# One ring of seven PSUM banks for every step of an attention layer, with the order string made anew

## Chip, cores and metric

One Trainium2 chip, all eight cores. The metric is the device time of the slowest core in microseconds (us); lower is better.

## What is computed

One layer on 4096 tokens of width 256 in fp32: attention with 16 heads of width 16 under a causal mask, and then a token-mixing feed-forward block, each with a layer norm ahead and a residual behind.

```python
q, k, v = (norm(x) @ w.T for w in (wq, wk, wv))            # 16 heads of 16
scores = einsum('bhqd,bhkd->bhqk', qh, kh) / sqrt(16)
attn = softmax(where(causal, scores, -10000.0))
x = x + einsum('bhqk,bhkd->bhqd', attn, vh).merged @ wo.T
n = norm(x); prev = n shifted by one token
r = sigmoid((mu_r * n + (1 - mu_r) * prev) @ W_r.T)
kk = square(relu((mu_k * n + (1 - mu_k) * prev) @ W_k.T))
x = x + r * (kk @ W_v.T)
```

## The kernel before

Every core holds the keys and values of all 4096 tokens and works on its own queries: eight runs of 63 rows spread over the sequence and a short one of 17 (the "mini" run), so that the causal work is even. The runs are taken in four ranges R (two runs each), the heads in four groups g; a pair (R, g) is a unit, and there are 16 of them in the order of `UNITS`.

A unit goes through these steps:

- `max` (320 in all, L1073 to L1101): TensorE scores one run against 512 keys for the heads of one half e of the array's rows and puts the result into one PSUM bank (L1091, two matmuls, for e = 0 on rows 0 to 63, for e = 1 on rows 64 to 127). VectorE reduces the bank to a row maximum (L876; the narrow remainders of a range at L874).
- `negmax` (L883 on VectorE, L646 to L653 on GpSimd) makes the negated maxima of the unit into fp16 parts, `turn_max` turns them on TensorE (L1104), ScalarE copies them out (L718), and `m_load` has SyncE place them among the queries (L566, L568).
- `score` (164 in all, L997): TensorE scores a block of up to four key blocks against the queries once more, keys on the partitions, into a pair of neighbouring banks, one for each e. ScalarE takes the exponential of the pair at once (L733) into one of six slots of `probs`. A score may be split into `half` and `score`, so that the half on one side of the array's rows runs beside a maximum on the other.
- `pv` (80 in all, L1161): TensorE multiplies the two scores of a block with the values into the eighth bank, `ctx_ps`.

Beside the units run the projections of the keys and queries (`project`, L1053, with a high half by ScalarE at L705 and a low half by VectorE at L858), the values (`value`, L1073, copied out at L699), the loads of x and the weights (L514 to L532), the bands of keys and queries that SyncE places (L476), and the output tail for each range (`ctx_turn` L1177, `back` L1188, `attn`, `gate`, `down` L1209, `turn2` L1218, `up` L1228; on VectorE L891 to L946).

The order is written out by hand: `ORDER` is a string with one letter for each step, which takes the next step of the stream with that letter ("m" for the maxima with `negmax`, `turn_max` and `m_load`, "s" for the halves and scores, "p" for `pv`, "f" for the output tail, "k", "q", "v", "l" for keys, queries, values, loads). All five engines walk the same plan, each picking its own instructions, so a wait on one engine holds back whatever the plan has behind it on that engine. In the stream "m" the steps `negmax`, `turn_max` and `m_load` of a unit stand ahead of the next unit's maxima.

The seven banks are dealt out in three ways. Up to the first score all steps take turns on seven banks. From there to the last `ctx_out`, scores own banks 0 to 3 as two pairs, score s taking pair s % 2, and everything else shares a ring of three banks, 4 to 6. Behind the last `ctx_out` all seven go round again. On TensorE, `own_bank` waits for the reader of the bank's last user, and `score_buffer_free` waits for the exponential of the score two back:

```python
def score_buffer_free(score):
    R, g, b, h = score
    s = score_unit[score]
    if s >= 2:
        pe.wait_ge(probs_ready, s - 1)
```

## Time and profile before

| | |
|---|---|
| time, median of 3 runs | 329.65 us (327.25 to 330.44) |
| profiled execution, its own time | 326.41 us |
| its span on the slowest core (core 2) | 324.7 us |
| spans of the eight cores | 321.3 to 324.7 us |
| TensorE busy (matmul) | 305.3 us, 94% |
| VectorE busy | 246.0 us, 76% |
| ScalarE busy | 217.5 us, 67% |
| GpSimd busy | 63.1 us, 19% |

Busy time is the time in which an engine had an instruction under way; matmuls overlap each other, and the end of each is modelled. A group of a line gives its instructions, their busy time together, the mean of one, and the idle time ahead of them with what ended it. All times in the profile are us from the start of the span on the core that took longest. In the timeline a bracket behind a row is the idle time of that engine ahead of it and what ended it.

### The profile page before, as it was taken

What the parts mean: (1) busy time and instruction counts of PE and PEld (TensorE: products, weight loads), DVE (VectorE), ACT (ScalarE), POOL (GpSimd) and SP (SyncE); (2) the same over time, 40 slices, a digit from 0 to 9 for tenths busy, and PEclk for the clock granted to TensorE, in tenths of its full rate; (3) what the DMA queues carried; (4) which work ended last, traced back from release to release, by engine and by line L of the source; (5) the groups of instructions that cost most, each with busy time, mean ns of one, the idle gap of its engine ahead of it and who ended that gap; (6) DMA issues with size and microseconds to landing.
All of it is one profiled execution on the core that took longest, in us unless ns stands there. A gap on an engine that the chain in (4) does not pass through costs nothing.

```text
span 324.7 us, 15200 instructions; the slowest of 8 cores (321.3 to 324.7 us)
## 1 busy us (share of the span) xinstructions
PE 305.3 (94%) x6796; PEld 216.0 (67%) x6796; DVE 246.0 (76%) x538; ACT 217.5 (67%) x317; POOL 63.1 (19%) x195
## 2 busy tenths in 40 slices
PE   8689998999998999999999999999999999999895
PEld 8446675555776775766666666777776677676673
DVE  3697247989885987898969989997998998971022
ACT  1345344433886975775874887888887888889932
POOL 5189104441221011001200201110101102020010
PEclk9799999999999999999989999999999999999999
DMA  5987899956054100001100101000000000000000
GB/s 162 278 196 125 123 166 169 155 88 92 18 141 95 26 29 0 4 18 37 37 18 4 36 4 40 6 5 3 21 4 19 6 4 4 4 4 19 4 2 19
DMA packets 10642, 17.76 MB, mean 55 GB/s; under 512 B 2202, under 2 KB 5226, under 8 KB 10554
## 3 DMA queue, kind: packets, MB, share of 16 engines
q1 hardware_dynamic: 10272, 16.63, 25.2%
q8 instruction: 54, 0.88, 1.1%
q0 software_dynamic: 160, 0.08, 0.2%
q14 instruction: 12, 0.10, 0.1%
q10 hardware_dynamic: 144, 0.07, 0.1%
HBM read 9.02 MB, written 0.53 MB: 29 GB/s over the span
## 4 chain that ended last, share of the span: by engine, by line
PE 51%; DVE 27%; issue 7%; DMA 5%; ACT 5%; POOL 2%; SPq 2%; POOLq 0%; ACTq 0%; DVEq 0%
DVE row_max L876 21%; PE ctx_ps L1161 14%; PE banks L1091 10%; PE banks L997 7%; PE banks L1053 6%; DMA values<-core_x 5%; PE banks L1073 5%; PE banks L1209 3%; ACT probs L733 3%; PE banks L1228 2%; DVE bn L790 1%; SPq L476 1%; PE banks L1037 1%; DVE shared L932 1%; DVE row_max L874 1%
## 5 line engine op out<-in xcount | busy, mean ns | idle before, releaser
L876 DVE TENSOR_REDUCE row_max<-banks 128x1 f32<-128x512 f32 x288 | 179.1, 684 | 24.1 <-PE banks L1091 17.9
L733 ACT ACTIVATE probs<-banks,pow_out 128x1008 f32<-128x1008 f32 (+3 forms) x164 | 161.7, 1035 | 26.2 <-PE banks L997 24.3
L1091 PE MATMUL banks<-keys,queries 59*64 59x512 f16 (+3 forms) x704 | 91.7, 361 | 3.9 <-DVE row_max L876 1.5
L1161 PE MATMUL ctx_ps<-probs,values 128*32 128x126 f32 (+1 forms) x2656 | 82.4, 265 | 1.3 <-issue 1.3
L997 PE MATMUL banks<-queries,keys 59*64 59x126 f16 (+1 forms) x2656 | 76.9, 216 | 1.5 <-ACT probs L733 1.4
L1161 PEld LDWEIGHTS ctx_ps<-probs,values 128*32 128x32 f32 x2656 | 63.2, 110 | 14.7 <-issue 10.9
L997 PEld LDWEIGHTS banks<-queries,keys 59*64 59x64 f16 x2656 | 58.3, 107 | 10.0 <-ACT probs L733 3.5
L1091 PEld LDWEIGHTS banks<-keys,queries 59*64 59x64 f16 x704 | 30.0, 105 | 33.9 <-DVE row_max L876 19.8
L664 POOL TENSOR_SCALAR_AFFINE_SELECT probs<-probs 62x126 f32<-62x126 f32 x64 | 18.8, 293 | 142.3 <-ACT probs L733 142.2
L1073 PE MATMUL banks<-wvT,shared 128*128 128x256 f32 x128 | 33.9, 392 | 0.2 <-DVE row_max L876 0.2
L1053 PE MATMUL banks<-shared,wkT 128*128 128x512 f32 x64 | 30.3, 606 | 2.0 <-ACT shared L688 1.4
L1073 PEld LDWEIGHTS banks<-wvT,shared 128*128 128x128 f32 x128 | 22.5, 190 | 7.2 <-issue 2.8
L705 ACT CAST halves<-banks 128x512 f16<-128x512 f32 x16 | 9.4, 585 | 26.5 <-PE banks L1053 26.5
L699 ACT COPY values<-banks 128x256 f32<-128x256 f32 x32 | 11.9, 375 | 16.4 <-PE banks L1073 13.3
L1053 PEld LDWEIGHTS banks<-shared,wkT 128*128 128x128 f32 x64 | 11.4, 190 | 13.8 <-issue 10.1
L858 DVE TENSOR_TENSOR halves<-banks,halves 128x512 f16<-128x512 f32 x16 | 10.7, 685 | 7.2 <-ACT halves L705 7.2
L790 DVE BATCH_NORM_STATS2 bn<-values 128x6 f32<-128x256 f32 x32 | 11.2, 411 | 5.5 <-DMA values<-core_x 5.5
L646 POOL TENSOR_SCALAR neg_max<-neg_max 128x4 f32<-128x4 f32 (+1 forms) x16 | 3.2, 203 | 61.3 <-DVE neg_max L883 61.3
L891 DVE RECIPROCAL recip<-banks 126x16 f32<-126x16 f32 (+3 forms) x7 | 1.6, 226 | 16.3 <-PE banks L1177 16.3
L616 POOL TENSOR_TENSOR rstd<-var_eps,half_minus 128x4 f32<-128x4 f32 (+1 forms) x10 | 9.6, 968 | 17.9 <-DVE var_eps L850 16.9
L629 POOL TENSOR_SCALAR values<-values,rstd 128x256 f32<-128x256 f32 x28 | 13.0, 481 | 0.7
L1209 PE MATMUL banks<-late,shared 128*126 128x256 f32 (+1 forms) x40 | 11.3, 405 | 0.6 <-DVE row_max L876 0.5
(120 smaller groups left out, 234.6 us busy)
## 6 DMA issues: line engine op xcount, KB each, us to landing
keys<-halves SPq DMA_DIRECT2D x48, 128.0 KB, 4.7
values<-core_x SPq DMA_DIRECT2D x8, 512.0 KB, 12.6
keys<-core_key_rows SPq DMA_DIRECT2D x16, 88.0 KB
shared<-core_xqp SPq DMA_DIRECT2D x1, 640.0 KB, 10.3
queries<-ctx_sb SPq DMA_DIRECT2D x4, 144.0 KB, 4.4
queries<-max_turned SPq DMA_DIRECT2D x32, 1.0 KB
shared<-core_xq SPq DMA_DIRECT2D x4, 126.0 KB
out<-shared SPq DMA_DIRECT2D x4, 126.0 KB
```

Of the source, the lines that this page charges most:

```text
L629: last = nc.gpsimd.tensor_scalar(src[0:p], src[0:p], rstd[0:p, i:i + 1], 1.0, ALU.mult, ALU.mult)
L664: nc.gpsimd.affine_select(own, own, [[0, 2], [1, RC]], ALU.is_ge, 0.0, base=-1, channel_multiplier=-1)\
L699: nc.scalar.copy(dst, bank[:, 0:D].rearrange("p (h d) -> p h d", d=DK)).then_inc(v_ready, 1)
L733: nc.scalar.activation(probs[:, s % PSLOTS, :, 0:w], scores[:, 2 * (s % 2):2 * (s % 2) + 2, 0:w], ACT.Exp, scale=pow_out[:, 5:6]).then_inc ...
L790: last = nc.vector.bn_stats(bn[0:p, i], src)
L876: nc.vector.reduce_max(row_max[:, slot, e, n, c:c + 1], bank, AXX).then_inc(max_done, 1)
L997: last = nc.tensor.matmul(out[head_rows(half, 64), e, at:at + TQ - first], keys_of(g, h, e, P * kb + 64 * half, 64), by_run(queries_of(g, ...
L1053: last = nc.tensor.matmul(bank, wT[name][:, c, P * oc:P * (oc + 1)], xqT[:, c, 0:QM] if which == "q" else xT[:, which, c], start=(c == 0), ...
L1073: last = nc.tensor.matmul(bank[:, 0:D], xT[:, j, c, P * k:P * (k + 1)], wT["wv"][:, c], start=(c == 0), stop=(c == NC - 1))
L1091: last = nc.tensor.matmul(bank[head_rows(x, 64), at:at + w], queries_of(g, x, e, slice(RS * r, RS * (r + 1))), keys_of(g, x, e, T * c, w), ...
L1161: last = nc.tensor.matmul(ctx_ps[32 * i:32 * i + 32, first:TQ], values[:, v0:v0 + 32], probs[:, slots[x], e, at:at + TQ - first], start=(k ...
L1209: last = nc.tensor.matmul(bank[0:p, 0:D], left[:, c, 0:p], late_w[right][:, c], start=(c == 0), stop=(c == NC - 1))
```

## The change

`SCORE_BANKS` and `RING` go; `BANKS` is 7. While the plan is walked once, every step that writes PSUM outside `ctx_ps` takes a bank by one rule, from the first step to the last: `take_banks` picks the bank (for a score: the two neighbouring banks) whose last taking lies furthest back. A score takes its pair at its `half` step. `held_before` keeps the steps that had the banks, and TensorE waits for the reader of each. So a score may now wait for a maximum's reduction (`max_done`) or another step's reader, and a maximum for an exponential (`probs_ready`).

Two waits of `pv` go: where a mask on GpSimd follows the exponential, `pv` waits for the mask alone, and it waits for the values only where its block reaches keys that no range ahead of it has read. The string `ORDER` is replaced as a whole; the streams are as they were.

```diff
-SCORE_BANKS = 4
-RING = 3
+BANKS = 7
...
-    "kkllklqllkklllkkvklvlklqlkqqqkkkkqkkvvkkkkkkkkqlvqvqvqkkkkqqqkkvqvlkvkvvvkvkkvvmkmmmkmlklmlvlkkkvmmm",
+    "lkkkqlklklqlkqllkkkvkqlvkqkkklkvlllkkkvkqvkqkkqvkkkqqkkkkqvvvvklqqlkqkkvvlkkvklkklkvklmmmvvvvvmmmkkv",
...
-    bank_of, before, last_in, early, ring, late = [], [], {}, 0, 0, 0
-        if plan.index(step) < first_score:
-            bank = early % (SCORE_BANKS + RING)
-            early += 1
-        elif plan.index(step) < last_ctx:
-            bank = SCORE_BANKS + ring % RING
-            ring += 1
...
+    bank_of, held_before, last_in, taken_at = {}, {}, [None] * BANKS, [0] * BANKS
+
+    def take_banks(step, at, size):
+
+        first = min(range(BANKS - size + 1), key=lambda b: (max(taken_at[b:b + size]), min(taken_at[b:b + size])))
+        for bank in sorted(range(first, first + size), key=lambda b: -taken_at[b]):
+            if last_in[bank] not in [None] + held_before.setdefault(step, []):
+                held_before[step].append(last_in[bank])
+            last_in[bank], taken_at[bank] = step, at
+        return first
+
+    for at, step in enumerate(plan, 1):
+        if step in unit_of:
+            bank_of[step] = take_banks(step, at, 1)
+        elif step[0] == "half" or step[0] == "score" and ("half",) + step[1:] not in number:
+            bank_of[step[1:]] = take_banks(("score",) + step[1:], at, 2)
...
-            def score_buffer_free(score):
+            def score_banks_free(score):
 
                 R, g, b, h = score
-                s = score_unit[score]
-                if s >= 2:
-
-                    pe.wait_ge(probs_ready, s - 1)
-                else:
-                    for early_step in before_scores[2 * s:2 * s + 2]:
-                        wait_released(pe, early_step)
+                for other in held_before.get(("score",) + score, []):
+                    wait_released(pe, other)
...
-                    pe.wait_ge(probs_ready, score_unit[R, g, b, 1] + 1)
                     if ("score", R, g, b, 1) in masked_through:
+
                         pe.wait_ge(probs_masked, masked_through["score", R, g, b, 1])
+                    else:
+                        pe.wait_ge(probs_ready, score_unit[R, g, b, 1] + 1)
...
-                    if g == 0:
+                    if g == 0 and BLOCKS[R][b][-1][0] >= (BLOCKS[R - 1][-1][-1][0] + 1 if R else 1):
                         pe.wait_ge(v_ready, BLOCKS[R][b][-1][0] + 1)
```

How the order moves is shown at three places. In these rows `banks` is the PSUM tensor, `keys`, `queries`, `probs` and `values` are the operands named above, `wkT` and `wvT` are turned weights, and `shared` holds the turned x. Lines shift by 3 to 12 (L1091 becomes L1079, L997 L985, L1161 L1150, L876 L873, L883 L880, L943 L940).

TensorE, the last steps ahead of the first maximum, before:

```order
L1073 MATMUL banks<-wvT,shared 128x256 [waits lo_mini_ready]
L1073 MATMUL banks<-wvT,shared 128x256
L1037 MATMUL banks<-eye,values 128x128 [waits v_ready,scaled]
L1037 MATMUL banks<-eye,values 128x128 x3
L1037 MATMUL banks<-eye,values 128x128 [waits lo_ready]
L1037 MATMUL banks<-eye,values 128x128 x3
L1073 MATMUL banks<-wvT,shared 128x256 [waits v_ready,xT_ready]
L1073 MATMUL banks<-wvT,shared 128x256
L1073 MATMUL banks<-wvT,shared 128x256 [waits lo_ready]
L1073 MATMUL banks<-wvT,shared 128x256
L1091 MATMUL banks<-keys,queries 64x512 [waits high_placed1,low_placed1,rows_placed_0,rows_placed_1,low_placed0,v_ready,high_placed0,consts_loaded]
```

TensorE, the same place in the changed kernel:

```order
L1025 MATMUL banks<-eye,values 128x128 [waits v_ready,scaled]
L1025 MATMUL banks<-eye,values 128x128 x3
L1025 MATMUL banks<-eye,values 128x128 [waits lo_ready]
L1025 MATMUL banks<-eye,values 128x128 x3
L1061 MATMUL banks<-wvT,shared 128x256 [waits lo_mini_ready]
L1061 MATMUL banks<-wvT,shared 128x256
L1041 MATMUL banks<-shared,wkT 128x512 [waits lo_ready,xT_ready]
L1041 MATMUL banks<-shared,wkT 128x512
L1041 MATMUL banks<-shared,wkT 128x512 [waits lo_ready]
L1041 MATMUL banks<-shared,wkT 128x512
L1079 MATMUL banks<-keys,queries 64x512 [waits high_placed1,low_placed1,rows_placed_0,rows_placed_1,low_placed0,v_ready,high_placed0,consts_loaded]
```

The projection of the fourth chunk of keys (four matmuls at L1041) has moved ahead of the first maximum; counted from the start of the kernel, two `value` steps fewer (8 for 10) stand ahead of it.

TensorE, the last steps of a unit in range 2 ahead of its 16-key remainders, before:

```order
L1091 MATMUL banks<-keys,queries 64x512 [waits max_done]
L1091 MATMUL banks<-keys,queries 64x512
L974 MATMUL banks<-eye_big,tri 64x62 x2
L997 MATMUL banks<-queries,keys 64x126 [waits probs_ready]
L997 MATMUL banks<-queries,keys 64x126 x15
L1091 MATMUL banks<-keys,queries 64x512 [waits max_done]
L1091 MATMUL banks<-keys,queries 64x512
L974 MATMUL banks<-eye_big,tri 64x62 x2
L997 MATMUL banks<-queries,keys 64x126 [waits probs_ready]
L997 MATMUL banks<-queries,keys 64x126 x7
L1091 MATMUL banks<-keys,queries 64x16 [waits max_done]
L1091 MATMUL banks<-keys,queries 64x16
```

TensorE, the same place in the changed kernel:

```order
L985 MATMUL banks<-queries,keys 64x126 [waits probs_ready]
L985 MATMUL banks<-queries,keys 64x126 x15
L1079 MATMUL banks<-keys,queries 64x512 [waits ctx_normed]
L1079 MATMUL banks<-keys,queries 64x512
L968 MATMUL banks<-eye_big,tri 64x62 x2
L1150 MATMUL ctx_ps<-probs,values 32x126 [waits probs_ready]
L1150 MATMUL ctx_ps<-probs,values 32x126 x15
L1079 MATMUL banks<-keys,queries 64x16 [waits probs_ready]
L1079 MATMUL banks<-keys,queries 64x16
L1079 MATMUL banks<-keys,queries 64x16 [waits probs_ready]
L1079 MATMUL banks<-keys,queries 64x16
L985 MATMUL banks<-queries,keys 64x126 [waits max_done]
```

Before, each maximum waits for another maximum and each score for an exponential, and the second score shown is cut in halves around a remainder. In the changed kernel the maxima wait for exponentials (`probs_ready`) or for a turned context (`ctx_normed`), the score at the end waits for a maximum, and the two remainders stand side by side.

VectorE, the end of the last unit of range 1 and the start of range 2, before:

```order
L932 SCALAR_TENSOR_TENSOR shared<-early,mu,shared 128x17 [waits mix_old_ready] x3
L876 TENSOR_REDUCE row_max<-banks 128x1 [waits work_ready] x4
L874 TENSOR_REDUCE row_max<-banks 128x2 [waits work_ready] x2
L883 TENSOR_REDUCE neg_max<-row_max 128x2x2 [waits max_parts_ready,max_done]
L876 TENSOR_REDUCE row_max<-banks 128x1 [waits neg_ready,work_ready]
L876 TENSOR_REDUCE row_max<-banks 128x1 [waits work_ready] x4
L943 SCALAR_TENSOR_TENSOR shared<-shared,banks 17x256 [waits tanh_ready,work_ready]
L946 SCALAR_TENSOR_TENSOR shared<-shared 17x256 [waits y_ready]
```

VectorE, the same place in the changed kernel:

```order
L929 SCALAR_TENSOR_TENSOR shared<-early,mu,shared 128x17 [waits mix_old_ready] x3
L873 TENSOR_REDUCE row_max<-banks 128x1 [waits work_ready]
L871 TENSOR_REDUCE row_max<-banks 128x2 [waits work_ready] x2
L880 TENSOR_REDUCE neg_max<-row_max 128x2x2 [waits max_parts_ready,max_done]
L940 SCALAR_TENSOR_TENSOR shared<-shared,banks 17x256 [waits tanh_ready,work_ready]
L943 SCALAR_TENSOR_TENSOR shared<-shared 17x256 [waits y_ready]
L873 TENSOR_REDUCE row_max<-banks 128x1 [waits neg_ready,work_ready]
L873 TENSOR_REDUCE row_max<-banks 128x1 [waits work_ready] x5
```

The two instructions of the mini run's output (L940, L943) have moved from among the next unit's maxima to the place straight behind the negated maxima.

## Rows read from the trace of the kernel before

**Rows 1.** The page: busy time, share of the span and instructions of each engine.
```profile
PE 305.3 (94%) x6796; PEld 216.0 (67%) x6796; DVE 246.0 (76%) x538; ACT 217.5 (67%) x317; POOL 63.1 (19%) x195
```
**Rows 2.** Stretches: busy us and instructions of each engine, granted clock, DMA share, GB/s.
```profile
57.00:85.00 28.00, 27.18 (x286) 15.67 (x289) 26.32 (x58) 12.01 (x23) 9.11 (x28) 1.00 0.62 97
85.00:150.00 65.00, 62.85 (x1642) 45.24 (x1632) 51.82 (x102) 47.55 (x75) 11.27 (x45) 1.00 0.17 44
150.00:190.00 40.00, 38.12 (x969) 26.12 (x968) 34.36 (x69) 28.89 (x42) 4.13 (x17) 0.96 0.08 24
190.00:291.00 101.00, 98.46 (x2966) 71.95 (x2966) 92.69 (x172) 85.13 (x101) 10.47 (x39) 1.00 0.04 10
291.00:311.00 20.00, 18.62 (x595) 14.09 (x589) 2.61 (x9) 19.14 (x27) 1.75 (x6) 1.00 0.04 11
```
**Rows 3.** Who waited for whom over the span: us in total, times, longest.
```profile
ACT probs L733 <- PE banks L997: 24.3, 56, 1.4
PEld banks L1091 <- DVE row_max L876: 19.8, 72, 0.8
DVE row_max L876 <- PE banks L1091: 17.9, 22, 2.1
```
**Rows 4.** The timeline of three engines at the end of a unit.
```profile
246.85 0.19 DVE L883 TENSOR_REDUCE neg_max<-row_max 128x4 f32<-128x32 f32 x1
247.13 0.19 POOL L646 TENSOR_SCALAR neg_max<-neg_max 128x4 f32<-128x4 f32 x1 [13.04 <-DVE neg_max L883]
247.57 0.22 POOL L653 TENSOR_TENSOR max_parts<-neg_max,max_parts 128x4 f16<-128x4 f32 x1
247.84 0.27 PE L1104 MATMUL banks<-eye_h,max_parts 128*4 128x128 f16 x2
248.05 0.41 PE L1091 MATMUL banks<-keys,queries 59*64 59x512 f16 x2
```
**Rows 5.** VectorE's first maxima behind a unit's end, four of eight such waits.
```profile
104.25 3.17 DVE L876 TENSOR_REDUCE row_max<-banks 128x1 f32<-128x512 f32 x5 [2.06 <-PE banks L1091]
169.72 0.69 DVE L876 TENSOR_REDUCE row_max<-banks 128x1 f32<-128x512 f32 x1 [1.86 <-PE banks L1091]
187.68 3.29 DVE L876 TENSOR_REDUCE row_max<-banks 128x1 f32<-128x512 f32 x5 [1.64 <-PE banks L1091]
269.12 7.46 DVE L876 TENSOR_REDUCE row_max<-banks 128x1 f32<-128x512 f32 x12 [1.42 <-PE banks L1091]
```
**Rows 6.** The longest wait within a unit, TensorE's stop ahead, and a run without waits.
```profile
99.62 1.89 DVE L876 TENSOR_REDUCE row_max<-banks 128x1 f32<-128x512 f32 x3 [1.86 <-PE banks L1091]
98.79 0.31 PE L1161 MATMUL ctx_ps<-probs,values 128*32 128x126 f32 x3 [1.29 <-issue]
251.70 15.57 DVE L876 TENSOR_REDUCE row_max<-banks 128x1 f32<-128x512 f32 x25
```
**Rows 7.** TensorE ahead of the first maximum, and VectorE there and at the sixth load.
```profile
35.65 1.88 PE L1053 MATMUL banks<-shared,wkT 128*128 128x512 f32 x4
43.41 1.89 PE L1073 MATMUL banks<-wvT,shared 128*128 128x256 f32 x8
45.70 0.69 DVE L876 TENSOR_REDUCE row_max<-banks 128x1 f32<-128x512 f32 x1 [4.25 <-PE banks L974]
55.72 1.41 DVE L790 BATCH_NORM_STATS2 bn<-values 128x6 f32<-128x256 f32 x4 [1.42 <-DMA values<-core_x]
```
**Rows 8.** Durations on TensorE and ScalarE: a pv, a score, its exponential, the last neg_max.
```profile
246.24 1.07 PE L1161 MATMUL ctx_ps<-probs,values 128*32 128x126 f32 x32
236.61 0.45 PE L997 MATMUL banks<-queries,keys 59*64 59x126 f16 x16
251.33 1.10 ACT L733 ACTIVATE probs<-banks,pow_out 128x1008 f32<-128x1008 f32 x1 [0.51 <-PE banks L997]
289.07 0.19 DVE L883 TENSOR_REDUCE neg_max<-row_max 128x4 f32<-128x32 f32 x1
```
**Rows 9.** VectorE: a reciprocal at a unit's end, one instruction of an output step.
```profile
247.94 0.26 DVE L891 RECIPROCAL recip<-banks 126x16 f32<-126x16 f32 x1 [0.90 <-PE banks L1177]
...
296.43 0.42 DVE L946 SCALAR_TENSOR_TENSOR shared<-shared 126x256 f32<-126x256 f32 x1
```

105 lines of the change are left out of this document (45 added, 60 removed).

## Prediction

> **What bounds the kernel now.** I read the page first, then a table of stretches, then the waits, and last the timelines of VectorE and TensorE. The page makes TensorE look like the bound, with 94% of the span, and VectorE at 76% like a helper [rows 1]. The table of stretches shows that these are averages over unlike parts [rows 2]. From 57 to 291 us VectorE is busy 26.32 + 51.82 + 34.36 + 92.69 = 205.2 of 234 us; in the longest stretch, 190 to 291, it is busy 92.69 of 101. Behind 291 it has next to nothing to do (2.61 of 20) and ScalarE is full (19.14 of 20).
>
> TensorE's busy time counts matmuls that overlap. A maximum's two matmuls cover 0.41 us and a score's sixteen 0.45, both with a tail that the next work runs beside, while VectorE needs 15.57 / 25 = 0.62 us for each maximum in the run without waits [rows 4, 6, 8]. So TensorE can make maxima faster than VectorE takes them, and its many short stops for row_max, 19.8 us in 72 [rows 3], are mostly TensorE waiting for a VectorE that is busy; taking those away wins nothing.
>
> The end of the kernel is then tied to the end of the maxima: the last neg_max starts at 289.07 [rows 8], and behind it stand the last unit's scores on ScalarE and the last output tile, 324.7 - 289.1 = 35.6 us. Nineteen scores stand behind the last maximum in the old order and nineteen in the new one, with the same number of elements. So the change is worth what it takes from VectorE's idle time ahead of 291 us, 234 - 205.2 = 28.8 us, plus what the beginning and the tail change.
>
> The Trainium skill, Perfetto Trace Analysis, section Identifying the Most-Contended Engine, says that occupancy is a fair measure of closeness to the limit for VectorE but not for TensorE's matmuls. By TensorE's 98.46 of 101 us, 2.5 us could be won between 190 and 291; by VectorE's 92.69, 8.3 us. The rows on durations agree with the rule, and I read the stretch by VectorE.
>
> **Where VectorE's 28.8 us go.** It waits 17.9 us in 22 pieces for the matmuls of a maximum [rows 3]. Going through its timeline, eight of the 22 stand at the first maximum of a unit; they are 1.42, 2.06, 1.08, 1.86, 1.64, 0.71, 1.44 and 1.42, together 11.6 us, four of them in [rows 5]. The other fourteen are 17.9 - 11.6 = 6.3 us, the longest 1.86 [rows 6]. The remaining 10.9 us are waits for ScalarE in projections and output steps, for x, and small ones; no bank is in them.
>
> The waits at a unit's end are a chain: neg_max at 246.85 on VectorE, GpSimd from 247.13 to 247.79, turn_max on TensorE at 247.84, the next maximum at 248.05 with 0.41 us [rows 4]. That is 248.46 - 247.04 = 1.42 us from neg_max's end, which is what the shortest uncovered waits are [rows 5]. The stream "m" puts turn_max ahead of the next maxima before and after, so no free bank lets a maximum past it. Only other work for VectorE in that hole helps.
>
> **The change, part by part.**
>
> Unit ends. In the new order VectorE has the mini run's output (two instructions of 0.42, by the one in [rows 9]) behind the neg_max that was followed by a wait of 1.86, and one such instruction behind the next, followed by 1.64 [rows 5]: 3 x 0.42 = 1.26 us less. One later end loses its two context instructions, which cost a wait of only 0.90 [rows 9]; it becomes up to 1.42, 0.5 more. The 2.06, 1.86 and 1.64 lie above the chain's 1.42 by 1.3 us in all, of which I take a third, 0.4. Term: -1.2, between +0.5 and -2.5.
>
> Supply within a unit. With three banks for maxima and all small work, at most three maxima are ready; three last 3 x 0.62 = 1.9 us, and a pv (1.07 [rows 8]) with a value or output step beside it comes near that. With seven banks by age, I counted on the plan which step held each bank. Of the 320 maxima 120 now take a bank from a score, whose exponential is mostly long done; where a maximum follows a maximum, 49 lie four or five maxima apart, none before. Runs of three and more maxima (halves of scores between them not counted) rise from 12 to 34, and the scores cut in halves fall from 54 to 30. So VectorE's queue is deeper ahead of long steps. Of the 6.3 us, 1.86 came while TensorE itself stood 1.29 us with nothing to wait for [rows 6], which no bank cures. That leaves 4.4. I take -3.5; bounds 0 and -6.3. But 66 maxima still wait for the maximum three back (166 before): with pairs and singles in turn, the rule of age often settles into pairs in banks 1-2 and 5-6 and singles in 0, 3 and 4, which is the old picture. That is why I don't take all.
>
> New waits. Of the 145 score pairs ahead of the last maximum, 83 now wait for a maximum and 30 for the exponential of the score just ahead; before, all waited for the score two back. A score and its exponential take 0.45 + 1.10 = 1.55 us less some overlap [rows 8]. Between such a pair the plan mostly has 1.4 us of TensorE's work, so the typical stop is 0.1 to 0.2 us; queued behind the stopped score are the next maxima, and VectorE feels it only with its queue empty. 30 x 0.15 = 4.5 us of stops, of which I let one in nine reach VectorE: +0.5. Bounds: 0, and +4.5 if all reach it. What ScalarE loses is covered: it is busy 85.13 of 101 us [rows 2].
>
> First maximum. TensorE runs without a break there. Ahead of the first maximum stand the fourth chunk's projection more, two steps of 1.88 = 3.76 us, and two values less, 1.89 us together [rows 7]: it comes 1.9 us later. The same work is gone behind it. VectorE stood 1.42 us for the sixth load of x shortly after, at 55.72 [rows 7], and that covers most. Term: +0.5, between 0 and +1.9. On SyncE's queue, one load of x now goes ahead of the queries' bands and the four late weights ahead of the sixth chunk's bands; the first band wait of a maximum lies behind TensorE's added work, and the sixth chunk is first read in range 2, so I cost both at nothing; if the bands land late, it is inside the +1.9.
>
> Tail. Scores have three pairs in place of two, so TensorE can be further ahead; ScalarE is idle 0.86 of 20 us there [rows 2]. Term: -0.3, between 0 and -0.9.
>
> Waits dropped in pv. The mask follows the exponential, so the wait for the mask contains the other. Zero, on both sides within 0.2.
>
> **Sum.** -1.2 - 3.5 + 0.5 + 0.5 - 0.3 = -4.0 us. The profiled execution took 326.41 us with a span of 324.7: 322.4 after. It lay 1% under the median of the runs shown; taking 4.0 off that median gives 329.65 - 4.0 = **325.6 us**. A measurement of this kernel can tell about 1% (3.3 us) from no change, so the forecast lies just beyond that.
>
> **The rivals.**
>
> A. No change that can be told. The order is still tied by VectorE's own work and the unit ends, and the ring falls back to two pairs and three singles for most of the time. For it: the unit ends hold 11.6 of the 17.9 us, and their chain is untouched; the 25 maxima in a row without a wait came with three banks [rows 6]. Against: fourteen waits within units stand in the trace. Only the unit ends' part comes, -1.2: 328.5 us.
>
> B. Slower. The place is the 30 pairs that take banks of the score just ahead, most of them between 85 and 190 us. TensorE, in order, stops at such a pair until the exponential is done, and the maxima behind it are late for VectorE. If the stop is 0.3 us at each and all of it reaches VectorE, that is +9 us against the -4.0: 334.6 us. It decides from the point where ScalarE's queue is more than one exponential (1.10) deep at the stop, since TensorE's 1.4 us in between covers no more than the score ahead. For it speaks that scores often come two in a row; against it, that ScalarE is idle for 24.3 us waiting for scores [rows 3], so its queue is mostly empty.
>
> C. More than forecast. All 6.3 us within units go, and the unit ends lose 2.5, with the beginning at 0 and the tail at -0.9: 329.65 - 9.7 = 320.0 us.
>
> D. The repeating waits at unit ends are a matter of banks after all, and go too: 11.6 + 3.5, 314.5 us. The chain in rows 4 speaks against it. The Trainium skill, Perfetto Trace Analysis, section Optimization Strategy, says that the same gap repeating on the engine that should be saturated can mean too little PSUM for the next tile; the gaps here repeat, and by that rule this rival would be the likeliest. The row shows GpSimd and turn_max between neg_max and the next maximum, so I give it little.
>
> **How the numbers follow.** Forecast (-2.5 to -6) 0.37, A 0.34, B 0.16, C 0.10, D 0.03. The likeliest's own range is 323.6 to 327.2. One per cent under 329.65 is 326.4, and I put 0.33 of its 0.37 below that and 0.04 above. Faster by over 1%: 0.33 + 0.10 + 0.03 = 0.46. Within 1%: 0.34 + 0.04 = 0.38. Slower: 0.16. The range leaves out D and half of C below and half of B above: 319.0 to 332.5.
>
> **What would show it.** Right: the last neg_max starts 3 to 5 us earlier than 289.07; VectorE's waits for the matmuls of maxima fall from 17.9 to about 13 us, with eight or so waits of 1.4 us at unit ends still there; the first reduction starts near 47.6; the stretch behind the last neg_max stays 35 to 36 us. TensorE's stops for row_max fall, with stops for probs in their place. Wrong: new waits of VectorE behind pairs that wait for probs (rival B), or a last neg_max at 289 again (A), or a tail longer than 36 us, which no term has.

## The result, and the profile after

| | before | after |
|---|---|---|
| time, median | 330.04 us (327.25, 329.65, 330.44, 359.43) | 324.60 us (4 runs, 324.09 to 324.79) |
| ratio, 95% interval | | 0.9859 (0.9823 to 0.9895) |
| profiled execution, its own time | 326.41 us | 324.79 us |
| its span on the slowest core | 324.7 us (core 2) | 323.1 us (core 5) |
| spans of the eight cores | 321.3 to 324.7 us | 320.7 to 323.1 us |
| last neg_max starts, slowest core | 289.07 us | 287.72 us |
| last neg_max starts, median of eight cores | 286.97 us | 286.80 us |

The change makes the kernel 1.4% faster. The forecast was 325.6 us, 1.2% under the median. The two profiled executions lie only 1.6 us apart, since that of before was one of the quicker ones; the traces say where the time went, the ratio says how much it is. In some runs of nearly every kernel cores of a die show a mean granted clock near 0.91 or lower (a mix of TensorE's two levels, 2.4 and 1.2 GHz) and take 15 us longer or more, so spans of experiments are compared below as the median over the cores with a mean granted clock of 0.97 or more in all runs of a kernel. By this measure the kernel before has 324.0 to 325.1 us in the three sets of runs that the experiments were compared in, and the changed one 321.5 (both in its own set and in one of these, where only two waits differ). In the profiled execution of the kernel before the median core took 322.7 us, some 2 us less than it usually does; no trace shows where those 2 us stand.

Stretches of the changed kernel, core 5 (length, then busy us and instructions of each engine, granted clock, DMA share, GB/s):

```profile
0.00:57.00 57.00, 50.37 (x231) 34.15 (x232) 30.17 (x110) 19.72 (x40) 24.81 (x53) 0.91 0.85 160
57.00:85.00 28.00, 25.71 (x229) 14.89 (x229) 25.26 (x59) 11.15 (x22) 9.72 (x34) 1.00 0.81 158
85.00:150.00 65.00, 64.28 (x1697) 45.91 (x1700) 55.28 (x107) 49.70 (x78) 10.85 (x42) 1.00 0.12 29
150.00:190.00 40.00, 39.28 (x1028) 27.03 (x1024) 35.01 (x74) 30.20 (x43) 4.95 (x21) 1.00 0.06 17
190.00:291.00 101.00, 97.57 (x2980) 69.83 (x2978) 92.43 (x175) 85.77 (x104) 10.47 (x39) 1.00 0.05 12
```

VectorE [rows 2] is busier by 3.5 us in 85 to 150 and as busy as before in 190 to 291. Who waited for whom over the span (us in total, times, longest), core 5:

```profile
ACT probs L730 <- PE banks L985: 25.6, 55, 1.6
DVE row_max L873 <- PE banks L1079: 12.7, 13, 2.0
PEld banks L1079 <- DVE row_max L873: 7.8, 29, 0.8
PEld banks L985 <- DVE row_max L873: 5.9, 16, 0.7
DVE row_max L873 <- PE banks L968: 5.2, 7, 2.3
PEld banks L985 <- ACT probs L730: 4.7, 15, 0.6
```

And one such row of the kernel before, core 2:

```profile
DVE row_max L876 <- PE banks L974: 5.0, 3, 4.2
```

Against [rows 3], VectorE waits 5.2 us less for maxima, and TensorE's stops for row_max ahead of a maximum fall from 72 to 29. New are the stops of scores for a reduction (5.9). The stops of scores for probs hardly grow: 4.7 in 15, against 3.5 in 11. One row moves the other way. Where a maximum is closed by the matmul of a causal mask, VectorE's wait for it is put down to that matmul (L974, now L968), and so it isn't in the 17.9. Behind the first neg_max these waits were 0.7 us and are 2.1 now: (0.26, 0.46) before, (0.19, 0.50, 0.41, 0.62, 0.35) after. With them VectorE waits 3.8 us less for maxima, not 5.2.

VectorE's first work behind the ends of units in the changed kernel, and two of the four waits that I count as within a unit (83.94, which stands behind other work of VectorE at the head of a unit, and 91.36), core 5:

```profile
83.94 6.96 DVE L873 TENSOR_REDUCE row_max<-banks 128x1 f32<-128x512 f32 x11 [0.41 <-PE banks L1079]
91.36 1.89 DVE L873 TENSOR_REDUCE row_max<-banks 128x1 f32<-128x512 f32 x3 [0.46 <-PE banks L1079]
95.87 5.47 DVE L873 TENSOR_REDUCE row_max<-banks 128x1 f32<-128x512 f32 x9 [1.95 <-PE banks L1079]
...
170.34 0.41 DVE L940 SCALAR_TENSOR_TENSOR shared<-shared,banks 17x256 f32<-17x256 f32 x1 [1.46 <-PE banks L1198]
187.06 0.42 DVE L900 TENSOR_TENSOR shared<-banks,shared 126x256 f32<-126x256 f32 x1 [0.69 <-PE banks L1198]
247.32 18.95 DVE L873 TENSOR_REDUCE row_max<-banks 128x1 f32<-128x512 f32 x30 [1.45 <-PE banks L1079]
268.08 11.64 DVE L873 TENSOR_REDUCE row_max<-banks 128x1 f32<-128x512 f32 x19 [1.42 <-PE banks L1079]
...
287.72 0.19 DVE L880 TENSOR_REDUCE neg_max<-row_max 128x4 f32<-128x32 f32 x1
```

Of the 13 waits, nine stand at ends of units (1.95, 1.71, 1.27, 1.03, 0.31, 0.71, 1.42, 1.45, 1.42, together 11.3 us) and four within (0.41, 0.46, 0.42, 0.18, together 1.5; 6.3 before). With the two waits of output steps that now stand in the holes, 1.46 and 0.69, the ends cost 13.4 us; before, with the waits for two reciprocals (0.90 and 0.80) counted alike, they cost 13.3. So the whole gain on VectorE's waits came within units, 7.0 us to 3.5 with the masked maxima.

And the start is later than forecast: the first reduction runs at 52.10 on core 5 and between 49.9 and 52.1 on all cores; before, between 44.2 and 47.1. The starts of neg_max set both together:

| neg_max of unit | 1st | 4th | 8th | 12th | last | 1st to last | 4th to last |
|---|---|---|---|---|---|---|---|
| before, core 2 | 54.12 | 77.15 | 129.10 | 202.32 | 289.07 | 234.95 | 211.92 |
| after, core 5 | 59.79 | 81.73 | 131.84 | 201.92 | 287.72 | 227.93 | 205.99 |
| before, median of eight | 53.23 | 76.62 | 128.09 | 200.22 | 286.97 | 233.51 | 210.33 |
| after, median of eight | 58.52 | 80.41 | 130.31 | 200.38 | 286.80 | 227.94 | 205.95 |

The medians are the better guide, as core 2 of the kernel before had a dip of the clock of its own: its granted clock is 0.72 from 166 to 172 us, and it needs 18.17 us from the tenth to the eleventh neg_max where the other seven cores need 17.07 to 17.09. By the medians 5.3 us are lost ahead of the first neg_max and 5.6 won from there to the last (4.4 of them from the fourth on), so in the two profiled executions the last neg_max starts at the same time. The tail is as it was: 323.1 - 287.7 = 35.4 us.

### The profile page after: what moved, and what is told of

It reads as the page before. It is cut to its first block, busy times and chain, and to the rows that moved or that the text cites. A ratio compares the mean times of both kernels' runs of the same rounds, so it can differ in the third digit from the quotient of the medians.

```text
span 323.1 us, 15259 instructions; the slowest of 8 cores (320.7 to 323.1 us)
## 1 busy us (share of the span) xinstructions
PE 303.8 (94%) x6796; PEld 212.7 (66%) x6796; DVE 244.3 (76%) x538; ACT 217.4 (67%) x317; POOL 63.1 (20%) x195
## 4 chain that ended last, share of the span: by engine, by line
PE 59%; DVE 19%; ACT 7%; DMA 6%; issue 6%; SPq 2%; POOL 1%; POOLq 0%; DVEq 0%; ACTq 0%
PE ctx_ps L1150 16%; DVE row_max L873 12%; PE banks L1079 10%; PE banks L985 9%; PE banks L1041 8%; ACT probs L730 6%; PE banks L1061 5%; DMA values<-core_x 4%; PE banks L1198 3%; DVE bn L787 2%; DMA early<-core_wq 2%; PE banks L1217 2%; PE banks L1025 1%; SPq L472 1%; PE banks L1092 1%
## 5 line engine op out<-in xcount | busy, mean ns | idle before, releaser
L873 DVE TENSOR_REDUCE row_max<-banks 128x1 f32<-128x512 f32 x288 | 177.8, 681 | 19.3 <-PE banks L1079 12.7
L1150 PE MATMUL ctx_ps<-probs,values 128*32 128x126 f32 (+1 forms) x2656 | 81.7, 264 | 0.5 <-POOL probs L660 0.4
L1079 PE MATMUL banks<-keys,queries 59*64 59x512 f16 (+3 forms) x704 | 77.9, 356 | 3.3 <-issue 2.1
L985 PE MATMUL banks<-queries,keys 59*64 59x126 f16 (+1 forms) x2656 | 69.5, 215 | 2.8 <-ACT probs L730 1.2
L1150 PEld LDWEIGHTS ctx_ps<-probs,values 128*32 128x32 f32 x2656 | 62.8, 109 | 13.4 <-issue 8.8
L985 PEld LDWEIGHTS banks<-queries,keys 59*64 59x64 f16 x2656 | 51.1, 106 | 21.8 <-issue 6.4
L1079 PEld LDWEIGHTS banks<-keys,queries 59*64 59x64 f16 x704 | 26.7, 105 | 23.5 <-issue 8.7
L1041 PE MATMUL banks<-shared,wkT 128*128 128x512 f32 x64 | 33.4, 660 | 1.5 <-DVE row_max L873 0.8
L1041 PEld LDWEIGHTS banks<-shared,wkT 128*128 128x128 f32 x64 | 12.4, 207 | 14.1 <-issue 12.4
L968 PE MATMUL banks<-eye_big,tri 62*64 62x62 f16 (+1 forms) x144 | 12.0, 188 | 0.0
```

Of the source, the lines that this page charges most:

```text
L873: nc.vector.reduce_max(row_max[:, slot, e, n, c:c + 1], bank, AXX).then_inc(max_done, 1)
L968: return nc.tensor.matmul(dst, left, right, start=False, stop=True, tile_position=tile_position)
L985: last = nc.tensor.matmul(banks[head_rows(half, 64), bank_of[score] + e, at:at + TQ - first], keys_of(g, h, e, P * kb + 64 * half, 64), by ...
L1041: last = nc.tensor.matmul(bank, wT[name][:, c, P * oc:P * (oc + 1)], xqT[:, c, 0:QM] if which == "q" else xT[:, which, c], start=(c == 0), ...
L1079: last = nc.tensor.matmul(bank[head_rows(x, 64), at:at + w], queries_of(g, x, e, slice(RS * r, RS * (r + 1))), keys_of(g, x, e, T * c, w), ...
L1150: last = nc.tensor.matmul(ctx_ps[32 * i:32 * i + 32, first:TQ], values[:, v0:v0 + 32], probs[:, slots[x], e, at:at + TQ - first], start=(k ...
```

## Experiments: each half of the change alone

**Order alone.** The file of before (four banks for scores, three in a ring for the rest), with the new string.

```diff
 SCORE_BANKS = 4
 RING = 3
...
-    "kkllklqllkklllkkvklvlklqlkqqqkkkkqkkvvkkkkkkkkqlvqvqvqkkkkqqqkkvqvlkvkvvvkvkkvvmkmmmkmlklmlvlkkkvmmm",
+    "lkkkqlklklqlkqllkkkvkqlvkqkkklkvlllkkkvkqvkqkkqvkkkqqkkkkqvvvvklqqlkqkkvvlkkvklkklkvklmmmvvvvvmmmkkv",
...
```

> The new order string with the old banks (scores on banks 0 to 3, three banks for the rest). Theory: order and banks work together, and the string's longer runs of maxima need the free banks; with three banks VectorE's waits for maxima are not shorter than before (17.9 us) while the first maximum is still some 6 us late, so it is slower than the kernel before, ratio 1.00 to 1.02. Rival, the order alone gives the gain: ratio 0.985, waits near 12.7 us.

Measured: spans 352.2 us (54 cores) against 324.6 of the kernel before, 8.5% more.

**Ring alone.** The changed file, with the old string.

```diff
 BANKS = 7
...
-    "lkkkqlklklqlkqllkkkvkqlvkqkkklkvlllkkkvkqvkqkkqvkkkqqkkkkqvvvvklqqlkqkkvvlkkvklkklkvklmmmvvvvvmmmkkv",
+    "kkllklqllkklllkkvklvlklqlkqqqkkkkqkkvvkkkkkkkkqlvqvqvqkkkkqqqkkvqvlkvkvvvkvkkvvmkmmmkmlklmlvlkkkvmmm",
...
```

> The old order string with the one ring of seven banks. Theory: the old string never asks for more than three maxima at a time, so the ring alone takes at most 1 to 2 us of VectorE's waits: ratio 0.995 to 1.00, first maximum at 44 to 47 us as before. Rival, the banks alone give the gain: ratio 0.985 or less, since the late start of the new string is missing too.

Measured: spans 349.9 us (54 cores), 7.8% more. Its waits, core 5 (clock 0.990):

```profile
ACT probs L730 <- PE banks L985: 41.7, 79, 1.9
DVE row_max L873 <- PE banks L1079: 30.6, 44, 3.4
PEld banks L985 <- ACT probs L730: 21.3, 36, 1.4
PEld banks L985 <- DVE row_max L873: 12.4, 21, 1.2
PE banks L985 <- ACT probs L730: 11.4, 23, 1.3
```

And those of the order alone, core 5 (clock 0.989):

```profile
ACT probs L733 <- PE banks L997: 39.4, 61, 2.8
DVE row_max L876 <- PE banks L1091: 27.0, 36, 3.4
PEld banks L1091 <- DVE row_max L876: 20.3, 54, 0.9
PEld banks L997 <- ACT probs L733: 11.5, 30, 1.1
```

Both expectations failed by a wide margin, the second in its sign too: by spans the order alone costs 27.6 us and the ring alone 25.3, and the two together win 2.5 to 3.6. In the ring-only kernel the scores stop for probs for 21.3 us in the weight loads alone, against 4.7 with the new string. That is rival B's mechanism at work (it can't be the cause of the order alone, where every score waits for the score two back): on the old string the rule of age gives 54 pairs the bank of the score just ahead; on the new string 30.

I then counted on the plan how much of TensorE's work lies between a bank's last user and its next one (for a score or a maximum that takes a bank from a score or a maximum, ahead of the last maximum), taking 0.41 us for a maximum, 0.45 for a score, 1.07 for a pv and 1.9 for a projection step [rows 7, 8]. Everything by which this falls short of 1.5 us, about a score and its exponential, I add up and call the shortfall. It is 8.6 us in the kernel before, 20.8 for the order alone, 20.9 for the ring alone and 3.4 in the changed kernel. The figures depend on what the small steps (turns, output steps) are taken to last, which the four durations don't say. Redone on the plans with 0.95 us for a value step, 0.5 for each small one gives 8.9, 19.7, 20.5 and 2.9, and 0.3 gives 14.1, 23.6, 23.6 and 5.0: the order stays, the distances don't. The next section puts this count to the test; it was formed after these two runs.

## Experiments: is it the distance between a bank's uses?

**Old order, banks from a list.** As the ring alone, but the bank of each step comes from a list of 620 numbers.

```diff
+DEALT = (
+    "6012364501623456014236540162362540163254601603215460154632630165401654623016546230154623016054160243",
...
-        first = min(range(BANKS - size + 1), key=lambda b: (max(taken_at[b:b + size]), min(taken_at[b:b + size])))
+        first = int("".join(DEALT)[len(bank_of)])
```

> The OLD order on one ring of seven, but each bank comes from a list of 620 numbers in place of the rule of age; the list gives every step the bank whose reader would be done first, counted on the plan. How much of TensorE's work lies between a bank's last user and its next, by the trace's durations: uses with under 1.5 us between them lack together 8.6 us in the kernel before, 20.9 us with the rule of age on the old order, 20.8 us with the new order on old banks, 3.4 us in the changed kernel and 9.3 us here. Theory (the short reuse is what made both halves alone slow): this kernel runs like the kernel before, 324 to 332 us (0.985 to 1.01), TensorE's stops for probs fall from 32 us in the ring-only kernel to under 12. Rival (the old order cannot live on a shared ring, whoever deals it, as scores and maxima then wait for each other's engines): 345 to 355 us as the ring alone.

Measured: ratio 1.0302 (1.0249 to 1.0355), spans 335.2 us. Neither expectation holds: it is 15 us under the ring alone with the same order and the same seven banks, but 11 over the kernel before, and its times, 338.7 to 339.5 us, lie over the 324 to 332 that I gave. From the fourth to the last neg_max it needs 216.7 us (medians over the cores) against 210.3 before and 237.0 with the rule of age; the stops of scores for probs are 3.9 us in 9 (weight loads). The rest is lost at the start, where my list was bad: it starts its fourth neg_max at 84.2, not 76.6, and the first on core 3 at 60.38. So dealing alone moves the steady part by 20 us.

**Six banks.** The changed kernel, order untouched.

```diff
-BANKS = 7
+BANKS = 6
```

> The changed kernel with BANKS = 6 in place of 7, order unchanged. By the same count the uses with under 1.5 us between them lack 34.5 us together (3.4 with seven). Theory (distance between a bank's uses sets the supply, at about 1 us of time for each us lacking, as the two halves alone cost 25 us for some 12 to 17 more): 350 to 370 us, with TensorE's stops for probs and for row_max both several times those of seven banks. Rival (TensorE has slack enough, and the order matters more than the bank count): under 335 us.

Measured: spans 371.6 us (27 cores), 14.7% more than before. Waits, core 4 (clock 0.986):

```profile
DVE row_max L873 <- PE banks L1079: 42.5, 52, 2.8
PEld banks L985 <- DVE row_max L873: 23.5, 33, 1.7
PEld banks L985 <- ACT probs L730: 22.0, 36, 1.5
```

The theory came out in kind; in size it lies at or above the upper end of the 350 to 370 us given, as the shortest time is 379.8. The Trainium skill, Perfetto Trace Analysis, section Optimization Strategy, says that the same gap repeating on the engine that should be saturated can mean too little PSUM for the next tile. Here the trace agrees as far as gaps inside a unit go: VectorE's 12.7 us in 13 became 42.5 in 52, and some 28 of the 42.5 stand within units, where it was 1.5. The repeating ones at the ends of units are another matter (below).

**Two steps moved, banks kept.** The output steps that stand in the holes behind the tenth and the eleventh neg_max go behind the next four maxima; every step keeps its bank by a list. In names of steps:

```text
changed kernel:  negmax_2_1 up_4 score_2_0_1_0 gate_4 down_4 turn_max_2_1 m_load_2_1 ...
here:            negmax_2_1 up_4 score_2_0_1_0 gate_4 turn_max_2_1 m_load_2_1 ... (4 maxima) ... down_4
changed kernel:  negmax_2_2 value_7_1 attn_1 turn_max_2_2 ...
here:            negmax_2_2 value_7_1 turn_max_2_2 ... (4 maxima) ... attn_1
```

> The changed kernel with the two output steps that stand right behind a neg_max (the mini run's last one, and the first step of the second output tile) moved behind the next four maxima; every step keeps its bank, by a list. Uses of a bank with under 1.5 us of TensorE's work between them lack 4.1 us (3.4 in the changed kernel). Theory (these fillers won nothing, as VectorE waited 1.46 and 0.69 us for them too): the last neg_max within 0.8 us of the changed kernel's. Rival (my unit-end term: each filler in the hole wins its own 0.4 us or more): 1.2 us or more later.

Measured: spans 326.7 us (34 cores) against 321.5, 5 more; the last neg_max at 288.52 after a first one at 56.93 (core 5). My theory was wrong, and the time is where the rival put it. All of it is local: from the 10th to the 11th neg_max 20.18 us in place of 17.49, and to the 12th 17.44 in place of 15.74, together +4.4 (four other cores, with a granted clock of 0.93 from 163 to 186 us, need 1.4 more); the four units behind them take 21.76, 22.01, 20.78 and 21.25 us in both kernels. VectorE there in this run:

```profile
166.97 2.69 DVE L884 TENSOR_REDUCE row_max<-banks 128x1 f32<-128x512 f32 x4 [1.67 <-PE banks L1090]
172.35 0.41 DVE L951 SCALAR_TENSOR_TENSOR shared<-shared,banks 17x256 f32<-17x256 f32 x1 [2.70 <-PE banks L1209]
...
186.89 2.48 DVE L884 TENSOR_REDUCE row_max<-banks 128x1 f32<-128x512 f32 x4 [1.42 <-PE banks L1090]
190.49 0.42 DVE L911 TENSOR_TENSOR shared<-banks,shared 126x256 f32<-126x256 f32 x1 [1.12 <-PE banks L1209]
```

In the changed kernel the wait of 1.46 for the output matmul ran inside the hole; here the hole is as wide (1.67) and the output step waits 2.70 more outside it. But that wait isn't the move's alone. The list that keeps the banks puts `down` of the mini run into bank 1 straight behind the score that holds it, and `attn` into bank 4 behind the score just ahead; in the changed kernel both stand behind a maximum nine and twelve steps back. TensorE, core 5 of this run:

```profile
171.29 1.02 PE L1209 MATMUL banks<-late,shared 128*17 128x256 f32 x4 [1.96 <-ACT probs L741]
189.35 1.10 PE L1209 MATMUL banks<-late,early 128*126 128x256 f32 x4 [0.67 <-ACT probs L741]
```

So 2.6 us of TensorE's stops in these two units come from the kept banks. A filler in the hole wins its own time and the wait for its producer, but 4.4 us is more than these two are worth.

**The same order, banks by the rule of age.** Only the list is taken out again.

```diff
-        first = int("".join(DEALT)[len(bank_of)])
+        first = min(range(BANKS - size + 1), key=lambda b: (max(taken_at[b:b + size]), min(taken_at[b:b + size])))
```

> The same order as the run with the two steps moved back, but with the rule of age dealing the banks, so the two moves change the bank of most later steps: the uses lack 8.4 us instead of 4.1, and 40 pairs wait for the score just ahead in place of 30. Theory (the deal, not the order, decides, and the order fits the deal by search): 3 to 8 us slower than the run with fixed banks. Rival (what the steps do decides, the deal is robust): within 1 us of it.

Measured: ratio 1.0126 (1.0026 to 1.0227), spans 329.0 us against 326.7, 2.3 us more, and 2.4 by the medians of the fourth to last neg_max: under the 3 to 8 that I gave, and over the rival's 1. In the two units where the moved steps stand, the rule of age is the better of the two, 36.4 us in place of 37.6 (33.2 in the changed kernel), and its output steps make VectorE wait 0.68 and 0.36 us for TensorE in place of 2.70 and 1.12. So the moves cost about 3.2 us there once the banks fit them, and what the new deal loses it loses later: two steps moved by a few places change the bank of most steps behind them, and 40 pairs take the bank of the score just ahead. All runs in a table (fourth to last neg_max as the median over the cores of the profiled execution with a clock of 0.97 or more):

| kernel | shortfall, us | 4th to last neg_max, us | spans, us |
|---|---|---|---|
| changed | 3.4 | 206.0 | 321.5 |
| steps moved, banks kept | 4.1 | 210.6 | 326.7 |
| steps moved, rule of age | 8.4 | 213.0 | 329.0 |
| before | 8.6 | 210.3 | 324.0 to 325.1 |
| old order, list | 9.3 | 216.7 | 335.2 |
| order alone | 20.8 | 235.1 | 352.2 |
| ring alone | 20.9 | 237.0 | 349.9 |
| six banks | 34.5 | 251.4 | 371.6 |

The time rises with the shortfall, by some 1.5 us for each us. The count was made after the fact for four rows and ahead of the runs for the other four. It puts the slow kernels apart from the quick ones, but not the quick ones in order: both kernels with the steps moved are slower than the kernel before, at a shortfall of half its size and of the same size. One reason is that it looks only at scores and maxima that take a bank, and the two stops above are of output steps. So distance carries much of the cost of each half alone, as the list shows with the order held fixed; that it is all of it is not shown.

## Experiments: the start

**The turning of wv later.** The changed kernel, with the second half of the first key projection ahead of the turning of wv.

```text
changed kernel:  project_0_0 wturn_wv x_load_3 rows_load_1 x_load_4 project_0_1
here:            project_0_0 project_0_1 wturn_wv x_load_3 rows_load_1 x_load_4
```

> The changed kernel, with the second half of the first key projection put ahead of the turn of wv. Theory: TensorE's stop of 2.9 us there goes, bands, queries and the first maximum come 2 to 3 us earlier (48 instead of 51 us), and as VectorE is near full behind it, most of it reaches the end: 2 us under the changed kernel, ratio to before near 0.980. Rival, the loads of x or the later part absorb it: same as the changed kernel, 0.986.

Measured: spans 321.2 us (28 cores) against 321.5; the first reduction at 49.3 to 49.7 us on the three cores with a clock of 0.999 or more, against 49.94 on such a core of the changed kernel. The theory of 2 to 3 us failed: nearly nothing came, though the stop that it aims at was long. TensorE in the changed kernel, core 7 (clock 0.999), its longest stop and its stop ahead of the first maximum, and the issue of the queries' last bands, their low half (the high half, from `ctx_sb`, goes 2.5 us ahead and lands in 6.6):

```profile
18.35 0.63 PE L1005 MATMUL banks<-eye,early 128*128 128x128 f32 x4 [2.94 <-DVE early L829]
...
43.98 3.70 PE L1041 MATMUL banks<-shared,wkT 128*128 128x512 f32 x8
49.47 0.42 PE L1079 MATMUL banks<-keys,queries 59*64 59x512 f16 x4 [1.79 <-issue]
...
40.08 1.17 SPq L472 DMA_DIRECT2D queries<-early  x2
...
queries<-early SPq DMA_DIRECT2D x2, 144.0 KB, 8.2
```

Before, on core 4 (clock 0.999):

```profile
36.34 1.19 SPq L476 DMA_DIRECT2D queries<-early  x2
...
queries<-early SPq DMA_DIRECT2D x2, 144.0 KB, 5.9
...
43.72 0.42 PE L1091 MATMUL banks<-keys,queries 59*64 59x512 f16 x4
```

The last figure of a band's row is the median time from issue to landing. Before, the low bands were issued from 36.34 and landed by about 43.4, and TensorE went into the first maximum at 43.72 without a stop. In the changed kernel they are issued 3.7 us later and take 2.3 longer, so they land by about 49.4, and the first maximum starts at 49.47. The profile puts TensorE's 1.79 us ahead of it down to "issue", so that the bands are what ends this stop is read from the times and from the waits of the instruction, not from a releaser. The first reduction comes 5.7 us later (49.94 against 44.20), and this splits in two. TensorE has finished its work ahead of the first maximum at 47.68, 4.0 us later than before: 1.9 of them the matmuls that the new order adds, the rest longer stops, of which the 2.94 is the largest. The last 1.79 are the stop. Cutting the 2.94 to 1.16 on core 7 of this run brought the low bands' issue forward by 0.43 us, to 39.65, and the first maximum by 0.34, to 49.13. Which step of the queries' projection holds the bands back was not taken apart.

**The new start alone.** The kernel before with its old banks; only the part of the order ahead of the first neg_max is the new one (104 steps).

> The kernel before with its old banks, and only the part of the order ahead of the first neg_max taken from the new one. Theory (the late start passes on to the end in most of its size): first reduction near 50 to 52, last neg_max 3.5 to 5 us later than in the kernel before, time 333 to 335 us (1.011 to 1.017). Rival (my prediction: VectorE's wait for x afterwards covers most of a late start): under 331 us (below 1.005).

Measured: ratio 1.0100 (1.0057 to 1.0143), spans 327.2 us (78 cores) against 324.0. By the medians over the eight cores of the profiled executions, the first reduction is at 50.6 in place of 45.0 and the last neg_max at 291.5 in place of 287.0: 5.6 us later at the start and 4.5 at the end. The theory's times of the trace are met, its ratio just short of the 1.011 that I gave; the rival, which was my prediction, is out. VectorE's wait for the sixth load of x gave some of the delay back: it is 0.65 to 0.89 us where it was 1.41 to 2.06.

**The old start on the new rest.** The mirror image: old order up to the first neg_max (100 steps), new behind it, ring of seven. It ran twice.

> The changed kernel, with the old order up to the first unit's neg_max and the new one behind. Theory: the late start costs the changed kernel its 5.7 us in full, and the part behind wins 7 us; so 4 to 6 us under the changed kernel, ratio to before 0.968 to 0.975, first maximum at 44 to 47, last neg_max near 282. Rival, the part behind catches up only because it starts late (loads and bands had landed by then): 0 to 2 us under the changed kernel.

> The same kernel as the graft before (old order up to the first neg_max, new order behind it), to get its ratio. Theory (the late start of the new order costs what it delays, and nothing gives it back): first reduction near 44 to 45, last neg_max near 282, time 320.5 to 322.5 us, 2.0 to 2.6% under the kernel before. Rival (what the first look showed on the undisturbed cores was chance, and a later wait eats the earlier start): 323 to 325 us, no different from the changed kernel.

Measured: spans 319.2 us (38 cores) and 317.3 us (44 cores) against 324.6 and 324.0 of the kernel before. Only one whole time can be compared, 321.7 us in the second set, where the kernel before took 326.9 to 329.8, so no interval can be given. First neg_max 52.39, last 281.69, both on core 7 (clock 0.998), where the changed kernel has 57.62 and 286.19. It is the fastest version of this study, 2.3 to 4.3 us under the changed kernel by spans (other sets of runs), where I gave 4 to 6. The parts add up: the new start alone costs 3.3 us, the rest alone wins 5.4 or 6.7, and together that is a gain of 2.1 to 3.4 where 2.5 to 3.6 was measured.

## Experiments: the ends of units, and the waits of pv

**turn_max behind two maxima.** The graft with its banks kept; in the stream of maxima the turn of a unit follows the next unit's first two maxima.

```diff
+    turn = []
     for R, g in UNITS:
-        maxima += max_steps(R, g) + [("negmax", R, g), ("turn_max", R, g), ("m_load", R, g)]
+        own = max_steps(R, g)
+        maxima += own[:2] + turn + own[2:] + [("negmax", R, g)]
+        turn = [("turn_max", R, g), ("m_load", R, g)]
```

> The graft (old order up to the first neg_max, new behind it), and in the stream of maxima the turn_max and m_load of a unit now stand behind the first two maxima of the next unit; the banks are those of the graft, fixed by a list. Theory (the waits of 1.4 us at the ends of units are the chain neg_max, GpSimd, turn_max, next maximum, and not a matter of banks): the waits at unit ends, 11.3 of the 12.7 us that VectorE waits for maxima, fall to under 6 us, and the last neg_max comes 4 to 8 us earlier than in the graft (281.7); spans 310 to 314 against 317.2. Rival (rival D of the prediction, or the scores of the next unit, whose maxima now reach the queries later, stop TensorE instead): the same waits or new ones, 316 to 320.

Measured: spans 324.2 us (36 cores), 5 to 7 more than the graft; the two profiled cores with a clock of 1.0 took 320.4 and 321.1. Both expectations missed: the first in its sign, and the rival's 316 to 320 is too low. There is little gain at the ends, and there are new losses. One end of the changed kernel on three engines, the same unit as in [rows 4]:

```profile
245.17 0.62 PE L985 MATMUL banks<-queries,keys 59*64 59x126 f16 x32
245.72 1.07 PE L1150 MATMUL ctx_ps<-probs,values 128*32 128x126 f32 x32
246.40 0.22 POOL L649 TENSOR_TENSOR max_parts<-neg_max,max_parts 128x4 f16<-128x4 f32 x1
246.67 0.27 PE L1092 MATMUL banks<-eye_h,max_parts 128*4 128x128 f16 x2
246.88 0.41 PE L1079 MATMUL banks<-keys,queries 59*64 59x512 f16 x4
```

And in this run (the pv, then at once a maximum, and VectorE's wait):

```profile
243.13 1.07 PE L1166 MATMUL ctx_ps<-probs,values 128*32 128x126 f32 x32
244.13 0.41 PE L1095 MATMUL banks<-keys,queries 59*64 59x512 f16 x4
...
244.57 1.89 DVE L889 TENSOR_REDUCE row_max<-banks 128x1 f32<-128x512 f32 x3 [1.29 <-PE banks L1095]
```

TensorE does not stand idle in the hole: it has two scores and a pv there, planned between neg_max and turn_max, and they end when GpSimd does, within 0.2 us. Taking turn_max out of the way only saves its own 0.2: 1.45 became 1.29, the next one 1.42 became 1.13. The new losses have a part that the kept banks bring: turn_max now stands closer to the step that takes its bank next, and TensorE stops for ScalarE's copy of the turned maxima, 2.5 us in four weight loads of maxima on core 4, where the graft has 0.2. So the run shows that turn_max alone does not hold the hole open; it does not price the move with banks that fit it. Whether the next maxima ahead of the scores as well would fill the hole was not tried.

**The waits of pv put back.**

```diff
                         pe.wait_ge(probs_masked, masked_through["score", R, g, b, 1])
-                    else:
-                        pe.wait_ge(probs_ready, score_unit[R, g, b, 1] + 1)
+                    pe.wait_ge(probs_ready, score_unit[R, g, b, 1] + 1)
...
-                    if g == 0 and BLOCKS[R][b][-1][0] >= (BLOCKS[R - 1][-1][-1][0] + 1 if R else 1):
+                    if g == 0:
```

> The changed kernel with the two waits of pv put back (for the exponential where a mask follows, and for the values in every block of g = 0). Theory (they were already met): the same within 0.3%, no stop of a pv longer than before. Rival (a wait costs TensorE's queue something each time, 80 pv): 1 us or more slower.

Measured: ratio 0.9852 (0.9779 to 0.9924) to the kernel before, spans 321.5 us (50 cores), the same as the changed kernel; the interval alone would still allow 0.7% either way.

## Why the prediction was right, and where it was not

The time was right, and the main mechanism too: the gain is in VectorE's waits for maxima within a unit, and most of it came. One step failed, the first maximum, and the rest of the change won more than its terms said, so the sum lies near the measured time partly by luck.

- **Supply within a unit** (-3.5, bounds 0 and -6.3): the waits in the row that I used fell from 6.3 to 1.5 us, -4.8, and the waits for masked maxima, which I had left out of the term, grew by 1.4. Together that is 7.0 to 3.5, the size of the term. What I did not see is that this is no property of the ring. The order and the rule fit each other, and the same seven banks lose 25 us with the old string.
- **First maximum** (+0.5, bounds 0 and +1.9): this step failed. The first reduction came 5.7 us later, not 1.9, and 3.3 us (spans) to 4.5 us (last neg_max) of it passed on to the end in the run of the new start alone. "TensorE runs without a break there" was read from the old order; in the new one its own stops ahead of the first maximum grow, and it gets there 4.0 us later. I wrote that the first band wait lies behind TensorE's added work and cost it at nothing; the last bands land 6.0 us later and the first maximum stops for another 1.79 us. I also let VectorE's wait of 1.42 us for a load cover most of the delay; it gave back 1 us or less, and VectorE is near full behind it.
- **Unit ends** (-1.2, between +0.5 and -2.5): the waits at the ends stayed, 13.3 us and 13.4 with the reciprocals and output steps counted alike, and 1.2 us of output steps now run beside them. The two units from the tenth neg_max on, with two of the three holes that got fillers, took 33.2 us in place of 33.5 to 33.6 (seven cores), supply included, so the size of the term can't be told from zero. Against the places four maxima later the two fillers are worth about 3.2 us, since their waits for TensorE fall into the hole too (4.4 with the kept banks and the 2.6 us of stops that these bring). And the chain through GpSimd that I named as the cause is only level with TensorE's own two scores and pv; either alone would hold the hole open.
- **New waits** (+0.5, up to +4.5): scores stop 4.7 us for probs and 5.9 us for reductions (weight loads), and VectorE's waits fell all the same. I had priced only the stops for probs. How much of either reaches VectorE was not measured by itself. With 54 pairs in place of 30 behind the score just ahead, rival B's mechanism is real: 21.3 us of stops in the ring-only kernel.
- **Tail** (-0.3): 35.6 became 35.4 us. **Waits dropped in pv** (0): no difference shows in the run with both put back.
- **The sum**: by the medians over the cores, 4.4 us were won from the fourth neg_max on, where my terms for it (ends, supply, new waits) gave 4.2; ahead of it 3.8 were lost, where I had 0.5. So the two profiled executions have the last neg_max at the same time, and the gain of the whole runs, 2.5 to 3.6 us by spans and 1.4% by times, holds some 2 us that the quick profiled execution of the kernel before does not show. In the runs with one part each, the start costs 3.3 us where I had 0.5, and the rest wins 5.4 to 6.7 where I had 4.5. The two misses run against each other; that the ratio (-1.4%) lies on the forecast (-1.2%) owes something to that.
- **The signs that I gave.** VectorE's waits for the matmuls of maxima fell to 12.7 us (about 13), the ends of units kept theirs, and the tail is 35.4 us. The first reduction is at 52.10 and not near 47.6, and the last neg_max 1.35 us earlier on the slowest cores, not 3 to 5. The stops for row_max ahead of a maximum fell, but stops of scores for reductions came in their place, more than stops for probs.
- **The rivals.** A (no change) fails by the interval. B and C didn't come. D said the repeating waits at unit ends are a matter of banks; they stayed at 11.3 us with the ring, and with six banks the added waits stand within units.

What stays open: which step delays the queries' bands; where the kernel before loses the 2 us that its profiled execution doesn't have; what the moved output steps and the moved turn_max would do with banks dealt to fit them; and whether the slope of 1.5 us for each us of shortfall holds for anything but this plan. Six and seven banks, two strings with small changes and three ways of dealing are all that was tried.

## What to carry to other kernels

Here the order string and the rule that deals the buffers worked only together: judge the two as a pair, and don't take the loss from either alone as a verdict on the other. Where a buffer rule depends on the order, moving two steps re-deals everything behind them. A fixed list stops that, but it can put the moved step into a buffer just used (a stop of 1.96 us here), so look at what the moved step itself waits for before you price the move. And when a steady part gets faster, look at the start by itself: of 5.6 us of delay ahead of the first work of a nearly full engine, 3.3 to 4.5 reached the end, and the wait for a load soon after it gave back 1 us or less.

## What was not expected

- Some stretches repeat to 0.01 to 0.02 us between two kernels that differ only ahead of them: on core 5 the last four units took 21.76, 22.01, 20.78 and 21.25 us in both. There a single profile tells a local change of 0.1 us, while whole runs tell 1%. It does not hold everywhere: from the sixth to the seventh neg_max the cores of the changed kernel need 10.82 to 11.95 us.
- One short dip of the clock is enough to mislead: core 2 of the kernel before, whose clock falls between 166 and 172 us, needs 1.1 us more there than the other seven cores. A stage is better compared by the median over the cores.
- The start is where the clock dips. Core 5 of the changed kernel had a granted clock of 0.91 from 0 to 57 us and its first neg_max at 59.79; core 7, with 1.00 there (2.4 GHz throughout), had it at 57.62. The page's slices of 8.1 us show the dip behind a first slice in which TensorE was busy for eight tenths; in the third the mean is near the lower level, 1.2 GHz:

```profile
PE   8799997889999999999999999899999999999985
...
PEclk9759999999999999999999999999999999999999
```
